# Attention heads with regrouped score rows, a split value product, and batch-norm statistics in the layernorm

## The diff under test

- Layernorm statistics: four bn_stats over 512 columns and one bn_aggr on VectorE stand in place of a square on ScalarE, a sum on VectorE and three small operations.
- Score blocks 0 to 7 use four PSUM regions in place of two. Two blocks share one maximum operation, and it looks at 512 columns of each in place of 1024. Blocks 8 to 15 look at 512 columns as well. (Any shift near the row maximum gives the same softmax.)
- vv2 is computed first, and the product with it (y1, 32 matmuls) goes ahead of the factor row's matmuls; vv1 follows, and its product (y2, 32 matmuls) comes last. Before, one group of 64 matmuls alternated between the two. The first combining operation waits for y1 and the factor row, the second for y2.
- Column sums and transposes move to other PSUM banks.

```diff
-        A("S", lambda s, bi=bi: s.activation(
-            xsq[:, :], x_t[bi][:, :], AF.Square, bias=0.0, scale=1.0,
-            accum_out=lnst[:, 0:1]), 1, [("Yx", xload[bi]), ("V", last_xsq_V)])
-        ssq = M("S")
-        A("V", lambda v, bi=bi: v.reduce_sum(lnst[:, 1:2], x_t[bi][:, :], axis=AX.X),
-          1, [("Yx", xload[bi])])
-        A("V", lambda v: v.tensor_scalar_mul(lnst[:, 2:3], lnst[:, 1:2], 1.0 / 2048.0), 1)
-        A("V", lambda v: v.tensor_mul(lnst[:, 3:4], lnst[:, 2:3], lnst[:, 2:3]), 1)
-        A("V", lambda v: v.tensor_scalar(lnst[:, 4:5], lnst[:, 0:1], 1.0 / 2048.0,
-                                         lnst[:, 3:4], ALU.mult, ALU.subtract),
-          1, [("S", ssq)])
+        def bnfn(v, bi=bi):
+            last = None
+            for i in range(4):
+                last = v.bn_stats(bnscr[:, 6 * i:6 * (i + 1)],
+                                  x_t[bi][:, 512 * i:512 * (i + 1)])
+            return last
+        A("V", bnfn, 1, [("Yx", xload[bi])])
+        A("V", lambda v: v.bn_aggr(lnst[:, 2:4], bnscr[:, :]), 1)
...
-            bank = 4 + (grp % 2)
+            bank = 6 + (grp % 2)
...
+        ta_marks = [0] * 16
+        vm_last = 0
         for rb in range(16):
             if rb < 8:
-                pofs = (rb % 2) * 1024
+                pofs = (rb % 4) * 1024
                 width = 1024
-                war = [("S", exp_done[rb - 2] if rb >= 2 else 0)]
+                war = [("S", exp_done[rb - 4])] if rb >= 4 else []
             else:
                 pofs = ((rb - 8) % 2) * 2048
                 width = 2048
                 if rb == 8:
-                    war = [("S", exp_done[6]), ("S", exp_done[7])]
+                    war = [("S", exp_done[5])]
                 elif rb == 9:
                     war = [("S", exp_done[7])]
                 else:
@@ -360,21 +360,34 @@
                         start=True, stop=True)
                 return last
             A("T", afn, 1, [("V", vq)] + war)
-            ta = M("T")
-            A("V", lambda v, rb=rb, pofs=pofs: v.reduce_max(
-                nM[:, rb:rb + 1], PS[:, pofs:pofs + 1024], axis=AX.X,
-                negate=True), 1, [("T", ta)])
-            vm = M("V")
-            A("S", lambda s, rb=rb, pofs=pofs: s.activation(
-                Ei[:, rb, :], PS[:, pofs:pofs + 1024], AF.Exp,
-                bias=nM[:, rb:rb + 1], scale=1.0,
-                accum_out=S1[:, rb:rb + 1]), 1, [("V", vm)])
-            if rb >= 8:
+            ta_marks[rb] = M("T")
+            if rb < 8 and rb % 2 == 1:
+                base = ((rb - 1) % 4) * 1024
+                A("V", lambda v, rb=rb, base=base: v.reduce_max(
+                    nM[:, rb - 1:rb + 1],
+                    bass.AP(PS, base, [[4096, 128], [1024, 2], [1, 512]]),
+                    axis=AX.X, negate=True), 1, [("T", ta_marks[rb])])
+                vm_last = M("V")
+                for r2 in (rb - 1, rb):
+                    A("S", lambda s, r2=r2: s.activation(
+                        Ei[:, r2, :], PS[:, (r2 % 4) * 1024:(r2 % 4) * 1024 + 1024],
+                        AF.Exp, bias=nM[:, r2:r2 + 1], scale=1.0,
+                        accum_out=S1[:, r2:r2 + 1]), 1, [("V", vm_last)])
+                    exp_done[r2] = M("S")
+            elif rb >= 8:
+                A("V", lambda v, rb=rb, pofs=pofs: v.reduce_max(
+                    nM[:, rb:rb + 1], PS[:, pofs:pofs + 512], axis=AX.X,
+                    negate=True), 1, [("T", ta_marks[rb])])
+                vm_last = M("V")
+                A("S", lambda s, rb=rb, pofs=pofs: s.activation(
+                    Ei[:, rb, :], PS[:, pofs:pofs + 1024], AF.Exp,
+                    bias=nM[:, rb:rb + 1], scale=1.0,
+                    accum_out=S1[:, rb:rb + 1]), 1, [("V", vm_last)])
                 A("S", lambda s, rb=rb, pofs=pofs: s.activation(
                     escr[:, :], PS[:, pofs + 1024:pofs + 2048], AF.Exp,
                     bias=nM[:, rb:rb + 1], scale=1.0,
                     accum_out=S2[:, rb:rb + 1]), 1)
-            exp_done[rb] = M("S")
+                exp_done[rb] = M("S")
...
+        def vv2fn(v, h=h):
+            last = None
+            for rb in range(16):
+                last = v.tensor_scalar_mul(vv2[:, rb, :],
+                                           rn[:, rb, 128 * h:128 * (h + 1)],
+                                           eMf[:, rb:rb + 1])
+            return last
+        A("V", vv2fn, 1, [("S", sem_marks)])
+        vvv2 = M("V")
         def csfn(t, h=h):
             last = None
             for jb in range(8):
                 for rb in range(8, 16):
                     last = t.matmul(
-                        PS[:, jb:jb + 1],
+                        PS[:, 3584 + jb:3584 + jb + 1],
                         Ei[:, rb, 128 * jb:128 * (jb + 1)],
                         eMb[:, rb:rb + 1],
                         start=(rb == 8), stop=(rb == 15))
             return last
-        A("T", csfn, 1, [("S", sem_marks)])
+        A("T", csfn, 1, [("S", sem_marks), ("V", vm_last)])
         tcs = M("T")
-        A("V", lambda v: v.tensor_copy(cs_sb[:, :], PS[:, 0:8]), 1, [("T", tcs)])
+        def y1fn(t, h=h):
+            last = None
+            for rb in range(16):
+                for n in range(2):
+                    last = t.matmul(PS[:, 512 * n:512 * (n + 1)],
+                                    vv2[:, rb, :], Ei[:, rb, 512 * n:512 * (n + 1)],
+                                    start=(rb == 0), stop=(rb == 15))
+            return last
+        A("T", y1fn, 1, [("V", vvv2), ("S", sexp_all)])
+        ty1 = M("T")
+        A("V", lambda v: v.tensor_copy(cs_sb[:, :], PS[:, 3584:3592]), 1, [("T", tcs)])
...
+        def vv1fn(v, h=h):
+            last = None
+            for rb in range(16):
+                last = v.tensor_scalar_mul(vv1[:, rb, :],
+                                           rn[:, rb, 128 * h:128 * (h + 1)],
+                                           rS[:, rb:rb + 1])
+            return last
+        A("V", vv1fn, 1)
+        vvv1 = M("V")
...
-        def vvfn(v, h=h):
-            last = None
-            for rb in range(16):
-                src = rn[:, rb, 128 * h:128 * (h + 1)]
-                last = v.tensor_scalar_mul(vv1[:, rb, :], src, rS[:, rb:rb + 1])
-                last = v.tensor_scalar_mul(vv2[:, rb, :], src, eMf[:, rb:rb + 1])
-            return last
-        A("V", vvfn, 1, [("S", sem_marks)])
-        vvv = M("V")
...
-        def yfn(t, h=h):
+        def y2fn(t, h=h):
             last = None
             for rb in range(16):
                 for n in range(2):
-                    last = t.matmul(PS[:, 512 + 512 * n:512 + 512 * (n + 1)],
-                                    vv2[:, rb, :], Ei[:, rb, 512 * n:512 * (n + 1)],
-                                    start=(rb == 0), stop=(rb == 15))
-                    last = t.matmul(PS[:, 1536 + 512 * n:1536 + 512 * (n + 1)],
+                    last = t.matmul(PS[:, 1024 + 512 * n:1024 + 512 * (n + 1)],
                                     vv1[:, rb, :], Ei[:, rb, 512 * n:512 * (n + 1)],
                                     start=(rb == 0), stop=(rb == 15))
             return last
-        A("T", yfn, 1, [("V", vvv), ("S", sexp_all)])
-        ty = M("T")
-        A("V", lambda v: v.tensor_tensor(scY1[:, :], PS[:, 512:1536], f_bc[:, :],
-                                         ALU.mult), 1, [("T", ty), ("V", vfbc)])
-        A("V", lambda v: v.tensor_tensor(scY2[:, :], scY1[:, :], PS[:, 1536:2560],
-                                         ALU.add), 1)
+        A("T", y2fn, 1, [("V", vvv1)])
+        ty2 = M("T")
+        A("V", lambda v: v.tensor_tensor(scY1[:, :], PS[:, 0:1024], f_bc[:, :],
+                                         ALU.mult), 1, [("T", ty1), ("V", vfbc)])
+        A("V", lambda v: v.tensor_tensor(scY2[:, :], scY1[:, :], PS[:, 1024:2048],
+                                         ALU.add), 1, [("T", ty2)])
```

More of the change, by code:

```diff
@@ L142, in build @@
     sd_row = sb("sd_row", [1, 2048], F32, 184 * KB)
+    bnscr = sb("bnscr", [128, 24], F32, sml + 2688)
     C_EPSLN, C_EPSRMS, C_NHALF, C_I128, C_I2048, C_NEG1 = range(6)
@@ L193, in build @@
         bj = tb % 2
-        A("S", lambda s, bi=bi: s.activation(
-            xsq[:, :], x_t[bi][:, :], AF.Square, bias=0.0, scale=1.0,
-            accum_out=lnst[:, 0:1]), 1, [("Yx", xload[bi]), ("V", last_xsq_V)])
-        ssq = M("S")
-        A("V", lambda v, bi=bi: v.reduce_sum(lnst[:, 1:2], x_t[bi][:, :], axis=AX.X),
-          1, [("Yx", xload[bi])])
-        A("V", lambda v: v.tensor_scalar_mul(lnst[:, 2:3], lnst[:, 1:2], 1.0 / 2048.0), 1)
-        A("V", lambda v: v.tensor_mul(lnst[:, 3:4], lnst[:, 2:3], lnst[:, 2:3]), 1)
-        A("V", lambda v: v.tensor_scalar(lnst[:, 4:5], lnst[:, 0:1], 1.0 / 2048.0,
-                                         lnst[:, 3:4], ALU.mult, ALU.subtract),
-          1, [("S", ssq)])
+        def bnfn(v, bi=bi):
[6 more added lines that the diff above has]
```

(3 more changed lines are left out.)

## The computation

```python
xn = layernorm(x)
w = (xn @ W.T) split into 16 heads of 128
q, k, v = rms_norm(w, g1), rms_norm(w, g2), rms_norm(w, g3)
att = q @ k.T / sqrt(128)
score = softmax(att, axis=-1) + softmax(att, axis=-2)
s = (score @ v) @ W
g = silu(ffn(xn))      # gate, up and down with int8 weights, inner width 8192
out = x + s * g
```

## Where the time went without the edit

| | us |
|---|---|
| median of 3 runs (lowest to highest) | 3944.58 (3879.53 to 3960.73) |
| time of the profiled execution | 3792.12 |
| span of its slowest core | 3790.6 |
| TensorE (PE) busy, share of the span | 2561.2, 68% |
| VectorE (DVE) busy, share | 996.4, 26% |
| ScalarE (ACT) busy, share | 712.2, 19% |
| TensorE busy in the stretch 670 to 1740 us (heads), 1070 us long | 576.12 |
| VectorE and ScalarE busy in that stretch | 462.29 and 389.47 |
| granted TensorE clock in that stretch, share of full speed | 0.61 |
| granted clock in 1900 to 2500 us (gate and up) | 0.95 |

### Its profile

One profiled execution on the slowest core, in us unless ns is written; L12 is line 12 of the kernel. 1 busy time (PEld: TensorE's weight loads), 2 busy tenths in 40 slices (PEclk: granted clock), 3 DMA queues, 4 the chain that ended last, 5 costly groups with the idle time before them and its releaser, 6 DMA issues.

```text
span 3790.6 us, 30090 instructions; the slowest of 8 cores (3773.4 to 3790.6 us)
## 1 busy us (share of the span) xinstructions
PE 2561.2 (68%) x11176; PEld 1045.5 (28%) x11176; DVE 996.4 (26%) x1539; ACT 712.2 (19%) x1130; POOL 138.1 (4%) x221
## 2 busy tenths in 40 slices
PE   2555555555555555555478999977666999986565
PEld 0222221111122111112133444432222444432222
DVE  1333334444444444443301222210101222210101
ACT  1222223344333334333300011000000011000000
POOL 0000000000000000000000000001110000001010
PEclk9777775565566565656678999999898999999898
DMA  6100000000000000000052333435555343335554
GB/s 134 34 34 34 34 1 0 1 1 0 1 1 0 0 1 1 1 1 1 12 99 112 152 159 136 175 133 178 209 178 211 133 171 140 155 138 181 200 177 147
DMA packets 56306, 329.21 MB, mean 87 GB/s; under 512 B 4961, under 2 KB 4961, under 8 KB 43873
## 3 DMA queue, kind: packets, MB, share of 16 engines
q0 software_dynamic: 48384, 285.23, 21.7%
q1 hardware_dynamic: 7778, 42.05, 3.0%
HBM read 197.24 MB, written 12.58 MB: 55 GB/s over the span
## 4 chain that ended last, share of the span: by engine, by line
PE 47%; DMA 21%; DVE 15%; ACT 10%; issue 6%; DVEq 0%; ACTq 0%; POOLq 0%; POOL 0%; PEldq 0%; SPq 0%
DMA wdb<-wd_in 17%; PE PS L559 12%; PE PS L565 12%; PE PS L270 7%; ACT Ei L368 5%; PE PS L356 5%; DVE nM L364 4%; PE PS L438 4%; PE PS L441 3%; PE PS L489 3%; ACT escr L373 2%; DMA whT<-wt_in 2%; DVE rnT L332 1%; DVE vv L421 1%; DVE vv L420 1%
## 5 line engine op out<-in xcount | busy, mean ns | idle before, releaser
L623 PE MATMUL PS<-wdb,fuse 128*128 128x512 bf16 x2048 | 536.5, 422 | 262.9 <-DMA wdb<-wd_in 238.7
L356 PE MATMUL PS<-rnT,rnTq 128*128 128x512 bf16 x768 | 350.9, 600 | 315.1 <-ACT Ei L368 145.4
L559 PE MATMUL PS<-xnT_lo,wgb 128*128 128x512 bf16 x2048 | 465.8, 381 | 23.3 <-DVE outs_t L654 19.1
L565 PE MATMUL PS<-xnT_lo,wub 128*128 128x512 bf16 x2048 | 462.9, 379 | 0.0
L368 ACT ACTIVATE Ei<-PS,nM 128x1024 bf16<-128x1024 f32 x256 | 285.4, 1115 | 788.1 <-DVE nM L364 773.9
L364 DVE TENSOR_REDUCE nM<-PS 128x1 f32<-128x1024 f32 x256 | 313.6, 1225 | 346.8 <-PE PS L356 340.2
L623 PEld LDWEIGHTS PS<-wdb,fuse 128*128 128x128 bf16 x2048 | 209.4, 106 | 590.0 <-issue 421.0
L583 DVE TENSOR_SCALAR guscr<-PS,suv 128x512 f32<-128x512 f32 x128 | 96.1, 751 | 695.6 <-ACT guscr L578 695.6
L559 PEld LDWEIGHTS PS<-xnT_lo,wgb 128*128 128x128 bf16 x2048 | 200.9, 98 | 268.8 <-issue 29.2
L565 PEld LDWEIGHTS PS<-xnT_lo,wub 128*128 128x128 bf16 x2048 | 200.4, 98 | 241.6
L438 PE MATMUL PS<-Ei,vv 128*128 128x512 bf16 x512 | 217.2, 424 | 70.3 <-DVE vv L421 70.3
(11 more groups left out here) (85 smaller groups left out, 1432.0 us busy)
## 6 DMA issues: line engine op xcount, KB each, us to landing
wdb<-wd_in POOLq DMA_DIRECT2D x128, 1024.0 KB, 5.3
wgb<-wg_in POOLq DMA_DIRECT2D x32, 2048.0 KB, 7.5
wub<-wu_in POOLq DMA_DIRECT2D x32, 2048.0 KB, 11.9
x_t<-x_in SPq DMA_DIRECT2D x16, 1024.0 KB, 5.7
whT<-wt_in POOLq DMA_DIRECT2D x8, 1024.0 KB, 14.4
xr_t<-x_in SPq DMA_DIRECT2D x8, 1024.0 KB, 6.6
out<-outs_t SPq DMA_DIRECT2D x8, 1024.0 KB, 4.4
ws_lo<-ws_in POOLq DMA_DIRECT2D x4, 1024.0 KB, 12.0
```

What stands on the lines that cost most here:

```text
L356: last = t.matmul(PS[:, pofs + 512 * n: pofs + 512 * (n + 1)], rnTq[:, 128 * rb:128 * (rb + 1)], rnT[:, 512 * n:512 * (n + 1)], start=True ...
L559: last = t.matmul(PS[:, pg:pg + 512], wgb[wbi][:, k, 128 * ib:128 * (ib + 1)], xnT_lo[:, k, 512 * sp:512 * (sp + 1)], start=(k == 0), stop ...
L565: last = t.matmul(PS[:, pu:pu + 512], wub[wbi][:, k, 128 * ib:128 * (ib + 1)], xnT_lo[:, k, 512 * sp:512 * (sp + 1)], start=(k == 0), stop ...
L623: last = t.matmul(PS[:, pofs + 512 * n:pofs + 512 * (n + 1)], fuse[:, ic, 256 * tp + 128 * tb2:256 * tp + 128 * (tb2 + 1)], wdb[wbi][:, u, ...
```

## A guess before measuring

In the 16 heads no engine is full: the chain product, maximum, exponential, region free sets the pace, then a serial chain of small steps. 8.5 plus 5 is 13.5 us a head, about 215 us: likeliest 3730 us, range 3590 to 3810.

## On the chip

Faster: a run takes 6.2% less time than it did.

The changed kernel takes 0.9376 of the time of the kernel before, 95% interval 0.9311 to 0.9441: it is faster by about 6%. Executions of this program have a slower state, into which the three first runs of the kernel before fell (median 3944.58 us); outside it, beside the experiments, that kernel takes 3785 to 3801 us and the changed kernel 3564.4 to 3572.2 us, and all comparisons here keep to such runs.

A forecast was written before the change was run, and what follows sets the result against it.

The forecast's parts named there:

- The gain of 215 us: All 16 heads: 8.5 us a head in the score loop and 5 behind it, together 13.5 us a head.
- The loop: Score loop: fewer and shorter ScalarE waits for maxima, about 8.5 us a head saved.
- one small term counted twice: Score loop: a maximum over 512 columns shortens four two-block cycles by 0.5 us each, 2 us a head.
- Behind the loop: After the last small exponential: value products start earlier, the head ends 4.5 to 7 us earlier, 5 taken.
- The factor row and its broadcast: Between y1 and y2 behind the loop: they cost 3.6 us more, as in the trace before.
- The named danger: Value products: break between y1 and y2 keeps 64 at 0.42 us, 11 us more a head; time near 3905 us.
- Layernorm: Layernorm statistics: no gain counted, since one pass over 2048 columns on VectorE replaces another.

## Afterwards

### Why the prediction was right about the mechanism and wrong about the time

**The main cause.** ScalarE, which does the exponentials of a head's 16 score blocks one after the other, waited 10.8 us a head for row maxima before and 1.7 us after; and the value products behind the loop start 3.0 us behind the last small exponential in place of 12.1. With the new loop alone (four regions, maxima over 512 columns, one for two of the early blocks) the heads got 129.1 us shorter, with the new order of the two value products alone 112.3 us, and with both and the new layernorm 226.2 us of the 226.9 by which the span fell.

**The time: wrong, and the step that failed is the starting number.** 3730 us was forecast with a range from 3590, and the changed kernel takes 3564 to 3572. The gain of 215 us was subtracted from 3944.58, the median of the first three runs, although the rows that gave the gain came from an execution of 3792.12 us. Repeated beside the experiments, the kernel before takes 3785 to 3801 us, so the starting number was about 150 us too high. 3792 - 215 = 3577, 0.3% from what was measured. The gap of 4% between the profiled execution and the timed runs was seen, and made only the range wider at its low end, and by too little.

**The loop: right, with one small term counted twice.** 8.5 us a head were forecast; in a head of the two traces the loop fell by 8.1 (44.05 to 35.94). The waits went where they were said to go: none is left in blocks 0 to 7, and 0.42 us at block 8 where 0.4 was forecast. The first exponential comes 0.85 us later (3.41 us behind the first product, 2.56 before) where about 1 was forecast. The estimate of 0.7 us for a maximum over 512 columns measured 0.69. The forecast took 0.5 us from each of four cycles in blocks 8 to 15, 2 us, but the wait at the first of them, block 8, had already been taken away; the other three waits fell from 0.93 to 0.42 us, 1.5 us together. The parts of the loop were weighed only afterwards: four regions with the old maximum took 111.0 us off the heads, the narrow maximum with two regions 69.4, the whole loop 129.1. The two take away in part the same waits, so their gains do not add; the additional regions are the larger of them, and either one alone gives more than half.

The Trainium skill, "VectorE: DVE Perf Modes", section "The perf-mode tier table (the rule you actually need)", says that a reduction has only the slowest mode. The trace agrees: 0.69 us for 512 columns and 1.23 for 1024, so the additional 512 take 0.53 us; and a sum over 1024 bf16 columns in the kernel before (line 285) takes 1.22 us, about as long as a maximum over as many in float32.

**Behind the loop: right in size, with terms off in both directions and some luck.** 5 us a head were forecast, of 4.5 to 7; in a head of the two traces the stretch from the last small exponential to the end of y_st fell by 5.5 (32.0 to 26.5). The forecast's own terms add up to 4.9 to 8.9 us, not to 4.5 to 7. The factor row and its broadcast cost less than said (2.6 us between y1 and y2, 3.6 forecast), and the products more: 9.9 and 8.8 us where 7 to 9 each was forecast. Together they took 18.7 us, more than the 18 at the upper end. So 5, from the low end of that sum, came out near because the products were slower than forecast.

**The named danger: real, but far smaller.** The strongest way to no gain was that the break between the products keeps all 64 at the slow step, 11 us more a head. The break does cost clock: behind a wait of 1.53 us the granted clock falls from 1.00 to 0.51, and y2, the second product of 32 matmuls, runs its first nine or so at the lower level, in 13 of 16 heads. That is 8.7 in place of 7.08 us, 1.7 us in such a head. With the wait filled by matmuls that nothing reads, y2 took 7.08 us in every head, the kernel took 3528 to 3531 us, and its heads were 28.0 us shorter than those of the changed kernel.

The Trainium skill, "TensorE: Matmul & The Clock Gate", section "What's actually happening", says that the engine's clock has two levels, 1.2 and 2.4 GHz, and that the lower one is the default from which activity frees it. The trace agrees: granted 0.50 to 0.51 or 1.00 in the stretches of a head of the changed kernel. By the formula for an isolated matmul in the section "Back-to-back issue gap" of the same page of the Trainium skill, 512 columns come to an estimated 427 and 216 ns. The trace agrees: the steps are 0.43 and 0.216 us. For a stream of weight loads and matmuls, which this is, that section of the Trainium skill names about 131 ns; the trace does not show that, and its 0.216 us decides.

**Layernorm: counted as nothing, and nearly nothing.** The first score product comes 4.0 us earlier, 0.25 us a tile. No run changed that part alone. Among the traces it starts at 578.1 to 580.7 us in the five kernels with the old statistics and at 569.4 to 574.3 in the three with the new ones, so a few microseconds of gain are likely, but their size is not settled.

### What to carry to other kernels

Subtract a forecast gain from the time of the execution whose rows gave it, and settle a gap between that and the timed runs before the sum, not in the range. Where one engine reads what another fills region by region, count the regions first: here two more of them took away waits that a shorter middle step only shortened, and the gains of the two overlap. If one engine's group of products has to be split, look at what the engine does in the gap: a short wait costs its own length and can cost, as in 13 of 16 heads here, what the clock loses behind it.

### What the runs showed of the hardware that was not expected

- What stands ahead of the same 32 matmuls decides their time: the second value product, y2, took 7.08 us where the wait ahead of it was filled with matmuls and 7.07 us where it stood directly behind y1 (16 of 16 heads in both kernels), and 8.6 to 8.8 us in 13 of 16 heads of the changed kernel, behind a wait of 1.53 us.
- With the old loop and the new order of the products the fall came in 7 of 16 heads (8.77, then 7.08 us in turn for most of the stage), with a wait of 1.53 us in slow and fast heads alike. So the wait alone does not decide it. In this kernel and the changed one together y2 was slow in exactly the 20 heads whose first product, y1, took 9.66 to 9.98 us, that is, in which the clock rose latest, and fast in the 12 whose y1 took 8.41 to 9.63 us. That is a match read from the traces; no run changed the length of y1 by itself.
- Six more matmuls a head in that wait, 96 in all, made the heads of the changed kernel 28.0 us shorter, 21.4 of them in y2.
